# One attention and mixture-of-experts kernel: the four stages after the attention made one stage, in two halves of the batches

## The chip, the cores and the metric

The kernel runs on one core of one Trainium2 chip. The metric is the device time of one execution in microseconds (us), the lower the better. The core has five engines that work side by side and wait for each other through semaphores: TensorE (PE in the profile, with its weight loads as PEld), VectorE (DVE), ScalarE (ACT), GpSimd (POOL) and SyncE (SP), which issues most transfers (DMAs).

## The reference

```python
h = _layernorm(x) * (1 + ca) + sa              # x: 8 batches x 1024 tokens x 128
x = x + ga * attention(h)                      # per token, over its 16 heads of 8
h = _layernorm(x) * (1 + cb) + sb
logits = h @ gate_w + gate_b                   # 8 experts
top_w, top_i = jax.lax.top_k(logits, 2)
gw = softmax(top_w)
out = sum over the two experts e of a token: gw_e * (gelu(h @ w1[e] + b1[e]) @ w2[e] + b2[e])
shared = gelu(h @ ws1 + bs1) @ ws2 + bs2       # 128 -> 512 -> 128, every token
x = x + gb * (out + shared)
```

## The kernel before

`attend` computes the attention of one batch after another and stores it to DRAM as `o_scratch`. Early in it, SyncE also fills `slots_scratch` with zeros: four transfers from `zeros`, in rows of 520 bytes. Then four stages follow, each a block of its own, with a barrier between two of them.

`merge` (8 batches) turns the attention output round on TensorE (L744), multiplies it by the output projection (L751), adds the residual (`x1`, L688), takes the layer norm on VectorE, turns the normalised rows round again (L759), modulates them on ScalarE (`h2T`, L727) and multiplies by the gate (L764). GpSimd adds the bias to the residual (L666) and makes the modulated rows a second time, in row layout (L674, L678).

`dispatch` takes the two best experts of every token on VectorE (L929 to L990, one chain of small steps over all 64 token columns), counts the tokens of each expert with two matmuls, and gives each of the 16384 choices a slot, so that each expert's slots are whole blocks of 512: 39 blocks. GpSimd writes the rows to their slots, 128 rows with one indirect transfer (L842, 128 of them). TensorE meanwhile computes the shared expert for 16 strips of 512 tokens (`ups`, `downs`, `gelus`, `add`).

`experts` runs over the 39 blocks with rings of three buffers. In a block TensorE does the first layer (`ups`, L1107 to L1109: each product as three products of high and low parts, since `w1` and `x` are split in two), the transposes of the next block (`turn`, L1098) and the second layer of the block before (`downs`, L1117). ScalarE rounds `w1` to its high part (L1147) and does the gelus (L1155); VectorE makes `x_high`, `w_low`, `x_low` (L1176 to L1181) and finishes the block before (L1195 to L1202); GpSimd writes the 512 finished rows to `results_scratch` with four indirect transfers (L1084). SyncE loads `w1`, `w2` and the rows of a block when their buffers come free (`ahead`).

`combine` reads both results of every token, adds them (L1264, GpSimd), gates them and adds `x1` (L1271, L1274, VectorE), one batch after the other, four buffers deep, and stores the output.

Instructions of one engine run in the order in which they are written; nothing reorders them over a wait.

Of the kernel before, what the change touches and what calls it, by code (L numbers as in the profile page):

```python
# [36 lines left out]
BT = 512  # L37
BLOCKS = 2 * NB * S // BT + NX - 1

RING = 3  # L40

# [27 lines left out]
def attend(nc, io, scr, mod, ident, rows, gated, ps):  # L69


    with ExitStack() as ctx:
# [3 lines left out]
        zeros, zeros_p, zeroed = sb("zeros", [P, BLOCKS, E + 2]), sem("zeros_p"), sem("slots_zeroed")  # L76
# [65 lines left out]
        def _(sp):  # L142
# [10 lines left out]
            sp.dma_start(scr["mod"].rearrange("j n e -> (j n) e"), modT[:, :]).then_inc(mod_stored, 16)  # L153
            sp.wait_ge(mod_stored, 16)
# [23 lines left out]
            sp.wait_ge(zeroed, BT // P * 16)  # L178
# [3 lines left out]
        def _(pool):  # L182
# [37 lines left out]
            nc.gpsimd.memset(zeros[:, :, :], 0.0).then_inc(zeros_p, 1)  # L220
# [332 lines left out]
def merge(nc, io, scr, keep, mod, ident, ps):  # L553

    x1, h2T, h2_rows, rows, logits, bog, wog = (
        keep[k] for k in ("x1", "h2T", "h2_rows", "rows", "logits", "bo_gated", "wo_gated"))
    with ExitStack() as ctx:
        sb = lambda n, s, d=F32: ctx.enter_context(nc.sbuf_tensor("merge_" + n, s, d))  # L560
        sem = lambda n: ctx.enter_context(nc.semaphore("merge_" + n))
        gw = sb("gate_w", [P, NX])
        o = [sb(f"o{b}", [P, C, E]) for b in range(2)]
        x = [sb(f"x_in{b}", [P, C, E]) for b in range(2)]
        xb = [sb(f"x_biased{b}", [P, C, E]) for b in range(2)]
        attn, xn = sb("attnT", [P, S]), [sb(f"xn{b}", [P, C, E]) for b in range(2)]
        h2 = [sb(f"h2T{b}", [P, S]) for b in range(2)]
        scaled = sb("scaled", [P, C, E])
        now = [sb(f"now{b}", [P, 2, 1]) for b in range(2)]
        stats, mean, var = sb("stats", [P, C, 6]), sb("mean", [P, C]), sb("var", [P, C])  # L570
        tmp = [sb(f"moment_tmp{k}", [P, C])[:, :] for k in range(3)]
        std, rstd = sb("std", [P, C]), sb("rstd", [P, C])
        w_in, consts_in, seen = sem("w_in"), sem("consts_in"), sem("waits_seen")
        o_in = [sem(f"o_in{b}") for b in range(2)]
        x_in = [sem(f"x_in{b}") for b in range(2)]
        o_tr, attn_a, xb_p, proj_mm = sem("o_tr"), sem("attn_a"), sem("x_biased_p"), sem("proj_mm")
        x1_v, ln_v, var_v, std_a, xn_v, xn_tr, h2_a = (
            sem("x1_v"), sem("ln_v"), sem("var_v"), sem("std_a"), sem("xn_v"), sem("xn_tr"), sem("h2_a"))
        scaled_p, h2_rows_p = sem("scaled_p"), sem("h2_rows_p")
        logit_mm, logit_v = sem("logit_mm"), sem("logit_v")  # L580
        h2_kept = [sem(f"h2_kept{b}") for b in range(2)]
        pA, pB, pC = (flat(ps[:, 2 * j:2 * j + 2, :]) for j in range(3))
        pD = ps[:, 6, 0:C * NX]
        x_dram = io["x"].rearrange("n (p c) e -> n p c e", c=C)
        o_dram = scr["o"].rearrange("n h (r c e) -> n (h r) c e", c=C, e=E)
        block = ctx.enter_context(nc.Block())

        def steps(engine, first, second):

            def one(n, b, i, before):  # L590
                first(n, b, i)
                if before:
                    second(*before)

            one(0, 0, 0, None)
            one(1, 1, 0, (0, 0, 0))
            with engine.Fori(1, NB // 2) as i:
                one(2 * i, 0, i, (2 * i - 1, 1, i - 1))
                one(2 * i + 1, 1, i, (2 * i, 0, i))
            second(NB - 1, 1, NB // 2 - 1)  # L600

        def steps_ahead(engine, first, ahead, second, last=None):

            def one(n, b, i, before, after):
                if first:
                    first(n, b)
                if after:
                    ahead(*after)
                if before:
                    second(*before)  # L610
                if last:
                    last(n)

            ahead(0, 0, 0)
            one(0, 0, 0, None, (1, 1, 0))
            one(1, 1, 0, (0, 0, 0), (2, 0, 1))
            with engine.Fori(1, NB // 2 - 1) as i:
                one(2 * i, 0, i, (2 * i - 1, 1, i - 1), (2 * i + 1, 1, i))
                one(2 * i + 1, 1, i, (2 * i, 0, i), (2 * i + 2, 0, i + 1))
            i = NB // 2 - 1  # L620
            one(2 * i, 0, i, (2 * i - 1, 1, i - 1), (2 * i + 1, 1, i))
            one(2 * i + 1, 1, i, (2 * i, 0, i), None)
            second(NB - 1, 1, i)

        @block.sync
        def _(sp):
# [16 lines left out]
            for n in range(2):  # L643
                sp.wait_ge(x1_v, n + 1)
                load(n + 2, n)
# [715 lines left out]
```

## Time and profile before

| | |
|---|---|
| median of 3 executions | 1034.33 us (1033.35 to 1037.59) |
| the profiled execution, its own time | 1036.07 us |
| its span, first to last instruction | 1034.2 us |
| PE busy | 811.9 us, 79% |
| POOL busy | 663.2 us, 64% |
| DVE busy | 649.3 us, 63% |
| ACT busy | 303.7 us, 29% |
| mean granted TensorE clock | 0.881 of full |
| chain that ended last | the last 44 us, all in `combine` |

The busy shares are means over stages with different limits, so that the stages have to be read one by one. In the rows further down a time in a timeline is counted from the span's start; "[12.22 <-DMA x]" behind a row is the engine's idle time just before it and what ended it; in a row of windows PEclk is the granted TensorE clock, 1.00 for 2.4 GHz and 0.50 for 1.2 GHz.

### The profile page before, as it was taken

How to read it: one execution, taken by the hardware profiler on the slowest of the kernel's cores; microseconds unless marked ns; L12 is line 12 of the kernel's file. 1: busy time of each engine (PE TensorE's matmuls, PEld its weight loads, DVE VectorE, ACT ScalarE, POOL GpSimd, SP SyncE). 2: the span in 40 equal slices, each digit the busy share in tenths (PEclk: the TensorE clock that was granted, in tenths of full speed). 3: DMA queues.
4: the chain of work that ended last, by engine and by line, in shares of the span. 5: the costliest groups of instructions: out<-in, count | busy, mean ns of one | idle time of the engine just before them, and what ended most of it. 6: DMA issues, size and time to landing. Idle time of an engine off the chain costs nothing. (4 is left out here: it accounts for less than half of the span.)

```text
span 1034.2 us, 14474 instructions
## 1 busy us (share of the span) xinstructions
PE 811.9 (79%) x4705; PEld 700.8 (68%) x4705; DVE 649.3 (63%) x1179; ACT 303.7 (29%) x501; POOL 663.2 (64%) x403
## 2 busy tenths in 40 slices
PE   4895999999999982678689949206999999999700
PEld 3784788888888872678457737205999999999600
DVE  4449898999999895799672213103555555555338
ACT  3312243132432110311143414003445544455200
POOL 3967497987979863465347777770555555555653
PEclk9898899999999995766589979656999999999955
DMA  5990100101010002342121111112555555555176
GB/s 170 213 202 5 41 21 22 41 1 41 12 29 21 1 20 90 123 177 83 67 83 62 52 49 52 52 52 76 171 169 162 162 168 164 171 167 154 57 262 230
DMA packets 79504, 100.63 MB, mean 97 GB/s; under 512 B 25872, under 2 KB 52144, under 8 KB 79344
## 3 DMA queue, kind: packets, MB, share of 16 engines
q1 hardware_dynamic: 70384, 81.46, 28.0%
q0 software_dynamic: 9088, 18.76, 5.4%
q8 instruction: 18, 0.29, 0.1%
q14 instruction: 14, 0.11, 0.0%
HBM read 58.46 MB, written 37.53 MB: 93 GB/s over the span
## 5 line engine op out<-in xcount | busy, mean ns | idle before, releaser
L193 POOL TENSOR_TENSOR attend_qk_prod<-attend_qkv 128x2048 f32<-128x2048 f32 x64 | 235.2, 3702 | 68.9 <-ACT attend_qkv L263 68.9
L1084 POOL DMA_INDIRECT results_scratch<-expert_y,expert_row x156 | 149.8, 960 | 137.6 <-DVE expert_y L1202 99.5
L513 PE MATMUL ps<-attend_qk_prod,ident 128*128 128x256 f32 x1024 | 230.4, 383 | 0.0
L513 PEld LDWEIGHTS ps<-attend_qk_prod,ident 128*128 128x128 f32 x1024 | 196.0, 193 | 29.5
L842 POOL DMA_INDIRECT slots_scratch<-h_rows,slot x128 | 126.6, 989 | 64.5 <-issue 38.4
L1155 ACT ACTIVATE expert_hid<-ps,w_b 128x512 f32<-128x512 f32 x156 | 106.5, 688 | 138.5 <-PE ps L1109 138.3
L1117 PE MATMUL ps<-w_b,expert_hid 128*128 128x128 f32 x1248 | 145.6, 275 | 0.0
L1117 PEld LDWEIGHTS ps<-w_b,expert_hid 128*128 128x128 f32 x1248 | 142.4, 192 | 0.1
L382 DVE TENSOR_REDUCE attend_sums<-attend_pv_prod_dve 128x128 f32<-128x2048 f32 x48 | 107.8, 2272 | 0.0
L375 DVE TENSOR_TENSOR attend_pv_prod_dve<-ps,attend_qkv 128x2048 f32<-128x2048 f32 x48 | 107.2, 2260 | 0.0
L1176 DVE CAST expert_x_high<-ps 128x512 fp32r<-128x512 f32 x39 | 27.0, 692 | 115.0 <-PE ps L1098 115.0
L863 PEld LDWEIGHTS ps<-dispatch_w,dispatch_hid 128*128 128x128 f32 x512 | 61.1, 196 | 22.4 <-DVE dispatch_part L909 15.4
L207 POOL TENSOR_TENSOR attend_pv_prod_pool<-attend_prob_last,attend_qkv 128x2048 f32<-128x2048 f32 x16 | 65.2, 4076 | 15.1 <-ACT attend_prob_last L269 15.1
L863 PE MATMUL ps<-dispatch_w,dispatch_hid 128*128 128x128 f32 x512 | 61.3, 280 | 14.6 <-DVE dispatch_part L909 14.6
L1098 PE MATMUL ps<-ident,expert_x 128*128 128x128 f32 x156 | 24.4, 280 | 56.6 <-DMA expert_x<-slots_scratch 54.6
L263 ACT ACTIVATE attend_qkv<-ps 128x384 f32<-128x384 f32 x64 | 31.2, 489 | 127.2 <-PE ps L503 127.2
L893 ACT ACTIVATE dispatch_hid<-ps,dispatch_b 128x512 f32<-128x512 f32 x64 | 43.6, 687 | 83.4 <-PE ps L853 83.4
L522 PEld LDWEIGHTS ps<-attend_pv_prod_pool,ident 128*128 128x128 f32 x512 | 62.1, 199 | 7.8 <-POOL attend_pv_prod_pool L207 6.5
L522 PE MATMUL ps<-attend_pv_prod_pool,ident 128*128 128x128 f32 x512 | 62.5, 282 | 6.3 <-POOL attend_pv_prod_pool L207 6.3
L853 PE MATMUL ps<-h2T,dispatch_w 128*128 (+1 forms) x128 | 62.5, 634 | 5.2 <-DMA dispatch_b_rows<-in_bs 5.2
L1107 PE MATMUL ps<-expert_x_high,expert_w_high 128*128 128x512 f32 x156 | 65.2, 418 | 0.0
L1195 DVE TENSOR_TENSOR expert_biased<-ps,b_rows 128x512 f32<-128x512 f32 x39 | 27.0, 692 | 60.7 <-PE ps L1117 53.4
(155 smaller groups left out, 1196.9 us busy)
## 6 DMA issues: line engine op xcount, KB each, us to landing
slots_scratch<-attend_zeros SPq DMA_DIRECT2D x4, 2535.0 KB, 32.3
expert_x<-slots_scratch SPq DMA_DIRECT2D x39, 260.0 KB, 3.0
w_b<-in_w_pack SPq DMA_DIRECT2D x39, 258.0 KB, 2.5
w<-in_w SPq DMA_DIRECT2D x39, 256.0 KB, 2.7
combine_y<-results_scratch SPq DMA_DIRECT2D x16, 512.0 KB, 7.1
attend_x<-in_x SPq DMA_DIRECT2D x8, 512.0 KB, 4.3
o_scratch<-attend_out SPq DMA_DIRECT2D x8, 512.0 KB, 3.3
merge_o<-o_scratch SPq DMA_DIRECT2D x8, 512.0 KB, 3.5
```

Source lines behind the costliest of these rows:

```text
L193: nc.gpsimd.tensor_tensor(qk_prod[c % QK_RING][:, :, :, :], q.unsqueeze(3).to_broadcast([P, D, H, H]), kk.unsqueeze(2).to_broadcast([P, D, ...
L207: nc.gpsimd.tensor_tensor(pv_pool[:, :, :, :], pr.unsqueeze(3).to_broadcast([P, H, H, D]), val.unsqueeze(2).to_broadcast([P, H, H, D]), AL ...
L375: nc.vector.tensor_tensor(pv_dve[j][:, :, :, :], pr.unsqueeze(2).to_broadcast([P, H, D, H]), val.unsqueeze(1).to_broadcast([P, H, D, H]), ...
L382: nc.vector.tensor_reduce(sums[:, j, :].rearrange("p (q d) -> p q d", q=H), pv_dve[j][:, :, :, :], AX.X, ALU.add).then_inc(pv_sum_v, 1)
L513: last = nc.tensor.matmul(score[g][:, j, :], ident[:, :], flat(qk_prod[c % QK_RING][:, d, :, :]), start=d == 0, stop=d == D - 1)
L522: last = nc.tensor.matmul(o_acc, ident[:, :], flat(pv_pool[:, k, :, :]), start=k == 0, stop=k == H - 1)
L842: nc.gpsimd.indirect_dma_start(scr["slots"], bass.IndirectOffsetOnAxis(ap=slot[:, k, t:t + 1], axis=0), h2_rows[:, t, :], None).then_inc(s ...
L863: last = nc.tensor.matmul(down[b][:, q * E:q * E + E], hid[b][:, j, q * P:q * P + P], w2[:, j, :], start=j == 0, stop=j == HC - 1)
L1084: nc.gpsimd.indirect_dma_start(scr["results"], bass.IndirectOffsetOnAxis(ap=row[b][:, q:q + 1], axis=0), y[b][:, q, :], None).then_inc(y_s ...
L1107: nc.tensor.matmul(up[j], w_high[b][:, part], x_high[b][:, :], start=True, stop=False)
L1117: last = nc.tensor.matmul(down[b][:, q * E:q * E + E], hid[b][:, j, q * P:q * P + P], w2[b][:, j * E:j * E + E], start=j == 0, stop=j == H ...
L1155: nc.scalar.activation(hid[b][:, j, :], up[j], ACT.Gelu, bias=w2[b][:, HID + j:HID + j + 1]).then_inc(gelu_a, 1)
```

## The change

`merge`, `dispatch`, `experts` and `combine` become one block, `feed`, without barriers inside. The batches are two halves of four. Half 0 is merged and routed; while half 1 is merged, GpSimd writes the rows of half 0 to their slots and TensorE computes the shared expert of half 0 strip by strip. Then half 1 is routed, the rest of the shared expert is computed, and 78 blocks of 256 slots follow, 39 for each half (the sum of slots is that of before). The rows of half 1 are written to their slots partly before the first block, partly one by one between the results of the first 34 blocks. In the blocks of half 1 the results of half 0 are summed, one strip of 512 tokens after every fourth block (`sum_after`); the eight strips of half 1 are summed at the end, two buffers deep.

The first layer's weights of all experts stay in SBUF, loaded once. The bias of the projection is added by TensorE (a second matmul into the same sum), the row layout is made by transposing `h2T` back on TensorE, and ScalarE normalises, so that GpSimd does nothing in the merge. In `attend` the fill of the slots comes from a small host array in 26 transfers, in rows of 1040 bytes, and two of four modulation rows are broadcast instead of four. All loops of `feed` are written out; nothing in it is a loop on the chip.

```diff
-BT = 512
-BLOCKS = 2 * NB * S // BT + NX - 1
+BT = 256
+HALVES = 2
+BLOCKS = 2 * NBH * S // BT + NX - 1
+ALL = HALVES * BLOCKS
...
-            sp.wait_ge(zeros_p, 1)
-            slots = scr["slots"].rearrange("(q m p) e -> q p m e", q=BT // P, p=P)
-            for q in range(BT // P):
-                sp.dma_start(slots[q], zeros[:, :, :]).then_inc(zeroed, 16)
+            sp.dma_start(flat(blank[:, :, :]), io["blank"]).then_inc(blank_in, 16)
+            sp.wait_ge(blank_in, 16)
+            slots = scr["slots"].rearrange("(i b p q) e -> i p b (q e)", b=RING, p=P, q=Q)
+            for i in range(ALL // RING):
+                sp.dma_start(slots[i], blank[:, :, :]).then_inc(blanked, 16)
...
+        FIRST_SUM = BLOCKS + 5
+        sum_after = {FIRST_SUM + 4 * u: u for u in range(HS)}
...
+            def load_w2(m):
+                b = m % RING
+                if m >= RING:
+                    sp.wait_ge(ebiased_v, m - RING + 1)
+                e = sp.value_load(block_expert[0:1, m:m + 1], min_val=0, max_val=NX - 1)
+                sp.dma_start(w2[b][:, :], io["w2_pack"][bass.ds(e, 1)].rearrange("o p k -> p (o k)")).then_inc(w2_in[b], 16)
...
+            for m in range(ALL):
+                if m + 2 < ALL:
+                    if m + 2 == BLOCKS:
+                        sp.wait_ge(block_v, 2)
+                    load_w2(m + 2)
+                if m + RING < ALL:
+                    load_ex(m + RING)
+                if m in sum_after:
+                    load_results(sum_after[m])
+                if m - 3 in sum_after:
+                    store(sum_after[m - 3])
+            for u in range(HS, STRIPS):
+                load_results(u)
+                if u > HS:
+                    store(u - 1)
...
+            scatter(1, range(AHEAD))
+            for m in range(ALL):
+                results(m)
+                if m < BETWEEN:
+                    scatter(1, [AHEAD + m])
+                if m - 2 in sum_after:
+                    add(sum_after[m - 2])
...
+            for n in range(NB + 1):
+                later = n >= NBH
+                if n not in (NBH, NB):
+                    for r in range(2):
+                        project(2 * n + r)
+                        if n + 1 < NB:
+                            turn_o(2 * n + 2 + r)
+                    if later:
+                        shared_ups(2 * (n - NBH))
+                if n > 0:
+                    for r in range(2):
+                        turn_xn(2 * n - 2 + r)
+                    if later and n not in (NBH, NB):
+                        shared_downs(2 * (n - NBH))
+                    for r in range(2):
+                        route(2 * n - 2 + r)
...
+                elif later:
+                    shared_ups(2 * (n - NBH) + 1)
+                    shared_downs(2 * (n - NBH) + 1)
+            for u in range(HS + 2, STRIPS):
+                shared_ups(u)
+                shared_downs(u)
...
+            for m in range(1, ALL):
+                expert_ups(m)
+                if m + 1 < ALL:
+                    turn_ex(m + 1)
+                expert_downs(m - 1)
...
+                if n < NB:
+                    normalise(n)
+                if later and n not in (NBH, NB):
+                    gelus(2 * (n - NBH) + 1)
...
+                    if later and n > NBH:
+                        add(2 * (n - NBH))
+                    if n > 0 and n != NBH:
+                        for r in range(2):
+                            keep_rows(2 * n - 2 + r)
+                    scales(n)
+                    if later and n > NBH:
+                        add(2 * (n - NBH) + 1)
...
+            for m in range(ALL):
+                if m + 1 < ALL:
+                    prepare(m + 1)
+                if m > 0:
+                    finish(m - 1)
+                if m - 3 in sum_after:
+                    sum_up(sum_after[m - 3])
```

In the new code `turn_o`, `project`, `turn_xn` and `route` are the merge's TensorE steps for a strip of 512 tokens (u); `keep_o`, `modulate` and `normalise` are ScalarE's and `join`, `aggregate`, `scales` and `keep_rows` VectorE's. `sum_up(u)` waits until GpSimd's `add(u)` has added the two results, then gates the sum and adds `x1`.

Three places in the order of instructions follow. First TensorE in the shared expert. Before, in `dispatch`, L853 is the first layer of a strip (four matmuls), L863 the second (sixteen), and both belong to one loop in which the first layer of a strip stands ahead of the second layer of the strip before it:

```order
L853 MATMUL ps<-h2T,dispatch_w1 128x512 x4
L871 MATMUL ps<-dispatch_total,upper 128x8
L872 MATMUL ps<-dispatch_total,dispatch_ones 128x8
L853 MATMUL ps<-h2T,dispatch_w1 128x512 x4
L863 MATMUL ps<-dispatch_w2,dispatch_hid0 128x128 x16
```

Now, in the step n = 5 (the merge of batch 5, with strips 2 and 3 of the shared expert; L849 is the first layer, L857 the second, L825 `turn_xn`, L833 and L838 `route`):

```order
L849 MATMUL ps<-feed_h2T2,feed_ws1 128x512 x4
L825 MATMUL ps<-ident,feed_space 128x128 x8
L857 MATMUL ps<-feed_ws2,feed_space 128x128 x16
L833 MATMUL ps<-feed_gate_w,feed_h2T8 128x8 x4
L838 MATMUL ps<-ident,feed_h2T8 128x128 x4
L833 MATMUL ps<-feed_gate_w,feed_h2T9 128x8 x4
L838 MATMUL ps<-ident,feed_h2T9 128x128 x4
L849 MATMUL ps<-feed_h2T3,feed_ws1 128x512 x4
L857 MATMUL ps<-feed_ws2,feed_space 128x128 x16
```

The second layer of a strip now stands right behind its own first layer (strip 3), and the merge's steps stand between the strips. Second, ScalarE in the same step; L978 are the gelus of the shared expert, L960 `modulate`, L965 and L969 `normalise`, ACT_TABLE_LOAD a change of the function table (before, the gelus of `dispatch` follow each other without one):

```order
L978 ACTIVATE feed_space<-ps,feed_bs1 128x512 x4
L960 ACTIVATE feed_h2T8<-ps,mod 128x512
L960 ACTIVATE feed_h2T9<-ps,mod 128x512
L965 ACT_TABLE_LOAD
L965 ACTIVATE feed_std<-feed_moment,feed_eps 128x8
L969 ACTIVATE feed_space<-feed_x1,feed_offset,feed_rstd 128x128 x8
L978 ACT_TABLE_LOAD
L978 ACTIVATE feed_space<-ps,feed_bs1 128x512 x4
```

The gelus of the second strip of a step stand behind the normalisation. Third, VectorE in the blocks. Before, in `experts`:

```order
L1195 TENSOR_TENSOR expert_biased0<-ps,b2_rows0 128x512
L50 REGISTER_ALU
L1199 CAST expert_row0<-expert_target0 128x4
L1202 TENSOR_SCALAR expert_y0<-expert_biased0,expert_weight0 128x128 x4
L1175 REGISTER_ALU
L1176 CAST expert_x_high0<-ps 128x512
L1179 TENSOR_TENSOR expert_w1_low0<-w1_0,expert_w1_high0 128x512
L1181 TENSOR_TENSOR expert_x_low0<-ps,expert_x_high0 128x512
```

Now, where a sum falls due (block 46 has just been finished, L1199 and L1201 are `sum_up(0)`):

```order
L1188 TENSOR_TENSOR feed_biased1<-ps,feed_b2_rows1 128x256
L1192 CAST feed_row1<-feed_meta1 128x2
L1194 TENSOR_TENSOR feed_space<-feed_biased1,feed_meta1 128x256
L1199 TENSOR_TENSOR feed_space<-feed_space,mod_rows 128x512
L1201 TENSOR_TENSOR feed_space<-feed_space,feed_x1 128x512
L1172 TENSOR_LOAD feed_block_expert
L1172 ISA x2
L1175 CAST feed_x_high1<-ps 128x256
```

And GpSimd at the same place (L773 are the results of one block, two indirect transfers; the last row of L773 ahead of L782 is block 46; L782 is `add(0)`):

```order
L773 DMA results_scratch<-feed_space,feed_row0 17152x128 x2
L773 DMA results_scratch<-feed_space,feed_row1 17152x128 x2
L773 DMA results_scratch<-feed_space,feed_row2 17152x128 x2
L773 DMA results_scratch<-feed_space,feed_row0 17152x128 x2
L773 DMA results_scratch<-feed_space,feed_row1 17152x128 x2
L782 TENSOR_TENSOR feed_space<-feed_space 128x512
L773 DMA results_scratch<-feed_space,feed_row2 17152x128 x2
```

VectorE's two new instructions stand behind the last result of block 46 (L1194) and ahead of the preparation of the block after next; GpSimd's addition stands behind the two transfers of that same result.

## Rows read from the trace of the kernel before

**Rows 1.** The page's head, and of its part 2 the data rate in 40 slices.

```profile
span 1034.2 us, 14474 instructions
...
GB/s 170 213 202 5 41 21 22 41 1 41 12 29 21 1 20 90 123 177 83 67 83 62 52 49 52 52 52 76 171 169 162 162 168 164 171 167 154 57 262 230
```

**Rows 2.** Timeline, attention, SP and DVE: start, us, engine, line, what.

```profile
18.16 41.95 SPq L161 DMA_DIRECT2D slots_scratch<-attend_zeros  x4
...
79.98 1.65 DVE L328 BATCH_NORM_STATS2 attend_stats<-attend_x 128x6 f32<-128x128 f32 x8 [12.22 <-DMA attend_x<-in_x]
```

**Rows 3.** Windows: us, busy of PE, PEld, DVE, ACT, POOL, PEclk, DMA share, GB/s.

```profile
405.00:510.00 105.00, 70.99 (x384) 66.77 (x384) 78.65 (x220) 22.02 (x26) 56.41 (x24) 0.65 0.36 127
```

**Rows 4.** Groups of instructions by line and form: busy, mean ns, idle before.

```profile
L60 DVE TENSOR_TENSOR merge_moment_tmp<-merge_stats 128x8 f32<-128x8 f32 x8 | 14.3, 1787 | 0.0
...
L893 ACT ACT_TABLE_LOAD x1 | 1.3, 1283 | 0.0
...
L1264 POOL TENSOR_TENSOR combine_out<-combine_y 128x1024 f32<-128x1024 f32 x8 | 21.7, 2726 | 20.6 <-DMA combine_y<-results_scratch 12.0 <-DMA out<-combine_out 8.6
```

**Rows 5.** Timeline, dispatch: the first and the last of 128 scatters, the next stage.

```profile
529.64 1.82 POOL L842 DMA_INDIRECT slots_scratch<-h_rows,slot  x1 [24.10 <-DVE slot L977]
...
695.63 0.96 POOL L842 DMA_INDIRECT slots_scratch<-h_rows,slot  x1 [0.30 <-issue]
703.63 1.29 SPq L1041 DMA_DIRECT2D expert_x<-slots_scratch  x3
```

**Rows 6.** Timeline of one block of 512, experts, all engines, most rows left out.

```profile
856.82 0.48 PE L1107 MATMUL ps<-expert_x_high,expert_w_high 128*128 128x512 f32 x1
...
858.02 0.33 SPq L776 DMA_DIRECT2D w_b<-in_w_pack  x1
...
859.68 0.60 PE L1098 MATMUL ps<-ident,expert_x 128*128 128x128 f32 x4
...
860.11 3.74 PE L1117 MATMUL ps<-w_b,expert_hid 128*128 128x128 f32 x32
860.31 0.69 DVE L1176 CAST expert_x_high<-ps 128x512 fp32r<-128x512 f32 x1 [1.54 <-PE ps L1098]
...
861.52 0.69 DVE L1181 TENSOR_TENSOR expert_x_low<-ps,expert_x_high 128x512 fp32r<-128x512 f32 x1
...
863.60 0.48 PE L1107 MATMUL ps<-expert_x_high,expert_w_high 128*128 128x512 f32 x1
```

**Rows 7.** Timeline, the end of experts: last result scatter, first transfer of combine.

```profile
983.10 0.96 POOL L1084 DMA_INDIRECT results_scratch<-expert_y,expert_row  x1 [0.30 <-issue]
989.86 7.97 SPq L1244 DMA_DIRECT2D combine_y<-results_scratch  x10
```

**Rows 8.** Timeline, merge: the last constant's transfer, one batch's projection at full clock.

```profile
412.68 0.61 SPq L642 DMA_DIRECT2D ids<-in_token_ids  x1
...
421.89 2.02 PE L751 MATMUL ps<-wo_gated,merge_attnT 128*128 128x128 f32 x16 [1.20 <-ACT merge_attnT L721]
```

**Rows 9.** DMA issues: KB each, median us from issue to landing.

```profile
expert_x<-slots_scratch SPq DMA_DIRECT2D x39, 260.0 KB, 3.0
...
ids<-in_token_ids SPq DMA_DIRECT2D x1, 32.0 KB, 5.5
```

**Rows 10.** Timeline, attention, ACT: the eight normalisations of a batch.

```profile
178.13 3.18 ACT L245 ACTIVATE attend_x<-attend_x,attend_offset,attend_rstd 128x128 f32<-128x128 f32 x8
```

**Rows 11.** Timeline, dispatch, PE: one strip of the shared expert at full clock.

```profile
575.50 3.60 PE L853 MATMUL ps<-h2T,dispatch_w 128*128 x8
...
578.93 3.73 PE L863 MATMUL ps<-dispatch_w,dispatch_hid 128*128 128x128 f32 x32
```

**Rows 12.** Timeline, dispatch, PE: a pause and the first layer behind it.

```profile
522.53 0.54 PE L871 MATMUL ps<-dispatch_total,upper 128*128 128x8 f32 x2 [4.75 <-DVE dispatch_total L950]
...
523.34 6.71 PE L853 MATMUL ps<-h2T,dispatch_w 128*128 128x512 f32 x8
```

**Rows 13.** Window behind that pause, columns as in rows 3.

```profile
523.00:529.40 6.40, 6.40 (x10) 2.84 (x10) 5.82 (x23) 1.93 (x3) 0.00 (x0) 0.50 0.00 0
```

More of the change, by code:

```diff
@@ L550, in _, with feed @@
             steps(pe, batch)
-def merge(nc, io, scr, keep, mod, ident, ps):
-    x1, h2T, h2_rows, rows, logits, bog, wog = (
-        keep[k] for k in ("x1", "h2T", "h2_rows", "rows", "logits", "bo_gated", "wo_gated"))
+def feed(nc, io, scr, mod, ident, rows, gated, ps):
+    STRIPS, SC, W = 2 * NB, C // 2, S // 2
+    HS = STRIPS // HALVES
+    RH = HS + 2
     with ExitStack() as ctx:
[L560 to L583, printed above, removed]
@@ new lines, in feed @@
+        w2 = ring("w2_b1_", [P, HID + HC], RING)
+        b2 = ring("b2_rows", [P, E], RING)
+        ex = ring("ex", [P, Q, ROW], RING)
+        x_high, x_low = (ring(n, [P, BT], RING, F32R) for n in ("x_high", "x_low"))
+        meta, row = ring("meta", [P, Q, 2], RING), ring("row", [P, Q], RING, I32)
+        three = lambda ap, c: ap.rearrange("p (c e) -> p c e", c=c)
+        with ExitStack() as early:
+            merged = early.enter_context(nc.sbuf_tensor("feed_merged", [P, 4 * S], F32))
+            o = [three(merged[:, b * S:b * S + S], C) for b in range(2)]
+            xin = [three(merged[:, (2 + b) * S:(3 + b) * S], C) for b in range(2)]
@@ L584, in merge @@
+        ex_tr = ps[:, 7, 0:BT]
         x_dram = io["x"].rearrange("n (p c) e -> n p c e", c=C)
+        out_dram = io["out"].rearrange("n (p c) e -> n p c e", c=C)
         o_dram = scr["o"].rearrange("n h (r c e) -> n (h r) c e", c=C, e=E)
+        slots = scr["slots"].rearrange("(m p q) e -> m p q e", p=P, q=Q)
+        tokens = scr["results"][SPARE:SPARE + 2 * NB * S].rearrange("(k n p c) e -> k n p c e", k=2, n=NB, p=P)
         block = ctx.enter_context(nc.Block())
[L588 to L623, printed above, removed]
+        chunks = lambda u: slice((u % 2) * SC, (u % 2) * SC + SC)
@@ new lines, in _ @@
+            sp.wait_ge(block_v, 1)
+            for m in range(2):
+                load_w2(m)
+            for m in range(RING):
+                load_ex(m)
+            for m in range(ALL):
[9 more added lines that the diff above has]
+                    store(sum_after[m - 3])
@@ new lines, in _ @@
+            pool.wait_ge(slot_v, 1)
+            scatter(0, range(2 * TH))
+            pool.wait_ge(slot_v, 2)
+            BETWEEN = BLOCKS - 5
+            AHEAD = 2 * TH - BETWEEN
+            scatter(1, range(AHEAD))
[5 more added lines that the diff above has]
+                    add(sum_after[m - 2])
+            for u in range(HS, STRIPS):
+                add(u)
@@ L1277, in block_kernel @@
+            for u in range(HS + 1, STRIPS):
+                add(u)
+            dve.wait_ge(w1_in, NX * 16)
+            prepare(0)
+            for m in range(ALL):
+                if m + 1 < ALL:
[4 more added lines that the diff above has]
+                    sum_up(sum_after[m - 3])
+            finish(ALL - 1)
+            for u in range(HS, STRIPS):
+                sum_up(u)
 def block_kernel(nc, io, out):
```

1095 lines of the change are left out of this document (516 added, 579 removed).

## The prediction

> **What bounds the kernel now.** I read the page first [rows 1]: no engine is busy over 80% of the span, so the stages have to be read apart. Then windows, timelines and groups, stage by stage. In the attention (to 403) the reader should see that the fill of the slots holds SyncE's queue for 41.95 us and that a batch of x lands so late that VectorE waits 12.22 us [rows 2]; the rest of that stage stays as it is. The merge [rows 3] has VectorE busy 78.65 us of 105, part of it not its own work: an addition of 8 elements takes 1.79 us in the mean [rows 4], because it stands beside GpSimd's tensor work; TensorE's granted clock is 0.65. The dispatch is a chain of 24.1 us on VectorE, then 128 scatters by GpSimd at (695.63 - 529.64)/127 = 1.31 us, and 8 us from the last to the next stage's first transfer [rows 5]; TensorE's shared expert lies under them. The experts are TensorE's: a block of 512 takes 863.60 - 856.82 = 6.78 us, and first layer, transposes and second layer follow without a gap [rows 6]. The end is serial: from the last scatter at 983.1 to 1034.2 there are 51 us [rows 1, 7].
>
> So scatters (128 x 1.31 = 168 us) and the end (51) look like the prize, and the reader might expect 100 us. I work out what takes their place.
>
> **Attention: about -8.** The fill has the same 10 MB. The 40 slices show 213 and 202 GB/s while it runs [rows 1]: 10.4 MB then take some 50 us. At that rate x comes 3 us earlier (1 MB less of modulation rows goes ahead of it); if rows twice as long remove the wait, 12. I take 8, nearer the upper end, since twice as few pieces move. Cost 0 elsewhere.
>
> **Merge of half 0: to 470.** TensorE's first projection now waits for all constants: the last is issued at 412.68 and takes 5.5 us [rows 8, 9], so 418.2, less 8: 410.2. A strip is 4.4 us of TensorE at full clock: 1.4 for projection and bias (16 records, a whole batch, take 2.02 [rows 8], and four bias products more), three times 0.6 for transposes (four: 0.60 [rows 6]), 1.0 for the gate. The loop that closes over a batch, with instructions of 0.7 on VectorE or ScalarE for 512 columns (0.69 [rows 6]): two transposes and two modulations 3.2, the routes with their copies 4.5, scales 0.5, eight normalisations 3.18 [rows 10]: 11.2 at full clock, 17.2 at half. I take 13.3 (below the middle, as TensorE has little idle time in it now). First batch 10, three loops 40, last routes 10: 470. Before, a batch took 105 / 8 = 13.1, so half 0 gains nothing.
>
> **Half 1 beside the shared expert: to 612.** A strip of the shared expert is 3.60 + 3.73 [rows 11], 7.2 us overlapped. In step n = 4 TensorE has two strips, then must wait for VectorE's routing of half 0 (about 14 us for half the width of the 24.1-us chain, an `add` of 2.3 inside it, the counts late behind the first layers): joins start some 21 us after the last route, a pause of 7, and the step ends at +28. In steps 5 to 7 TensorE's work is 8.7 + 14.3 = 23 us. Walking through the order: the second strip's third product waits for a gelu, that gelu for a table load (1.28 [rows 4]) behind eight normalisations (3.18), these for `scales`, `keep_rows` and the last route. That is 0.8 + 0.5 + 3.2 + 1.3 + 0.7 = 6.5 us less two products of 0.86: a pause of 4.9. With 1.2 before the second route (`add` stands ahead of `keep_rows`), 1.1 each at the second projection and the modulations, 1.0 ahead of the second layer, a step is 32.8; step 5 is 3 longer, as ScalarE is still normalising batch 4.
>
> Now the clock. The row is a pause of 4.75 us in the dispatch, behind which eight records take 6.71 [rows 12] against 3.60 elsewhere [rows 11], and the granted clock is 0.50 over 6.4 us [rows 13]: 3.4 us lost. I charge 3.4 for each of the four long pauses. 470 + 31 + 39 + 2 x 36 = 612. GpSimd's 64 scatters, 84 us, are hidden in it.
>
> **Rest of the shared expert: to 691.** Eight strips, first and second layer no longer overlapped: 3.5 + 0.9 for the last gelu + 3.7 = 8 each, 8 more for routes and routing: 72; then `add` and `prepare` of block 0, 4; first block alone, 3. The second block starts at 691 (before, that stage issued its first transfer at 703.63 [rows 5]).
>
> **Blocks: 266 + 8 + 36 + 16.** Halving a block halves its TensorE time: 3.39. Its loads get half the time. SyncE issues `w2` 1.20 us after the block's first product [rows 6]; now a register load stands between, then `w2`, the bias rows and, 1.5 us behind the finished sum, the next rows, which take 3.0 to land [rows 9]. Sum to load to transposes (0.3), second layer (1.8), latency and sum (0.6): 7.2 us, once in two blocks, so 3.6; the rows are half as large, so it may be 3.4. I take 3.5 (ends 3.4 and 3.9, the latter if the landing grows by 0.6): 76 x 3.5 = 266. In the first 34 blocks GpSimd has three scatters, 3.8 us, against 3.5; its ring lets it lag by 6 us; rows of half 1 come late by about as much: 8 together.
>
> The sums are not hidden. `sum_up` stands behind the last result of a block on VectorE, and waits for GpSimd's addition, which stands behind that result's two transfers. VectorE stands still for 0.3 + 2 x (0.96 + 0.30) [rows 7] + an addition of 512 columns (under half of 2.73 [rows 4], as VectorE is still meanwhile: 1.2) = 4.0 us, then does two instructions (1.4), and only then prepares the block that TensorE needs: x_high to the end of x_low is 861.52 + 0.69 - 860.31 = 1.9 for 512 [rows 6], 1.4 now. Slack there is 0.9, so TensorE pauses 4.5 us, eight times: 36. Below it there is no lower end that a row would give: an engine's order is fixed. After each pause the clock may fall: nothing or 3.4 each; I take 2, for eight 16.
>
> The Trainium skill ("TensorE: Matmul & The Clock Gate", section "Loop structure matters more than you think") says that waits between bursts of matmuls send TensorE back to its lower rate. By that rule all eight pauses pay, 27 in place of 16, and the time would be 1071. The pause in [rows 12] agrees with it.
>
> 691 + 326 = 1017.
>
> **End: 1060.** Last second layer 5 (clear of the ring), result 1.0, scatters and landing 4.5: the sums of half 1 start at 1027.5. Eight strips, two buffers: load 4, add 1.2 to 2.4 beside VectorE, two instructions, and the next load waits in SyncE's queue behind a store: 7.2 us for two strips, 4 x 7.2 + 4 = 33. So half the data of before, but in a shallower ring: 38 us in place of 51. 1060.5, against the profiled span of 1034.2; the median of the runs is 1034.33, the span to 0.1, so I give **1060** without a correction.
>
> **The rivals.** *The clock holds* (faster): pauses of 5 us leave it at 2.4 GHz, and the merge loops at 11.2. Saved: 6 in half 0, 14 in half 1, 16 in the blocks, 36: 1024. For it: the trace prices one such pause only, and two products of 8 columns stood behind that one; against: that they took the low rate nonetheless [rows 12, 13]. It decides only if 31 of the 36 are saved (1029 is 0.5% below). *The sums find cover* (faster): if VectorE had its result out so early that GpSimd is done in time, 52 fall away: 1008. Against: GpSimd's addition cannot start before the result that VectorE has just written. *Transfers hold the blocks* (slower): landing of 3.6 in place of 3.0, from scatters, sums and more small pieces on the same queues, gives 3.9 a block, 76 x 0.4 = 30 more: 1090. For it: three transfers in the queue ahead of TensorE's transposes and no more spare time; against: bytes per us about as before.
>
> **How the numbers follow.** Forecast (pauses paid about half) 0.55, its own range 1038 to 1080; clock holds 0.15 (1024); sums covered 0.07 (1008); transfers 0.15 (1090 and more); between forecast and the faster cases 0.08 (1029 to 1039). The other unknowns: attention -4 to +5, loops of half 0 -6 to +12, the end 4 either way. 1015 to 1098 leaves 2 in 10 out. About 0.5% is what a measurement of this kernel can tell from no change: faster 0.22, same 0.10, slower 0.68.
>
> **What would show it.** Attention: the wait at L328 shrinks to a few us. Half 0: loops of 11 to 15 us. Steps 5 to 7: a pause of TensorE near 5 us behind the normalisations, 33 to 37 a step. Blocks: 3.4 to 3.6 apart, every fourth of half 1 longer by 4 to 8, with VectorE idle on GpSimd's addition ahead of L1199. End: 30 to 36 us of sums. I am wrong if the clock stays at 1.00 through these pauses, if steps are under 30 us, or if blocks stand 3.8 apart.

## The result and the profile after

The changed kernel takes 1080.13 us (median of 4, 1075.65 to 1085.04), the kernel before 1034.37: ratio 1.0438, 95% interval 1.0378 to 1.0497. It is slower, as forecast, by 46 us where 26 were predicted; 1080 lies inside the stated range of 1015 to 1098. Its profiled execution took 1075.65 us. The page's head, and of its part 2 the granted clock and the data rate in 40 slices, for [rows 1]:

```profile
span 1073.8 us, 16076 instructions
...
PE 852.6 (79%) x5305; PEld 739.8 (69%) x5305; DVE 652.9 (61%) x1309; ACT 389.0 (36%) x788; POOL 607.6 (57%) x390
...
PEclk9999999999999857689988999999999999899965
...
GB/s 156 336 51 40 1 40 40 1 39 23 16 20 1 20 145 138 98 25 124 50 63 10 6 53 23 125 169 157 161 158 152 146 172 151 140 167 151 142 112 137
```

TensorE has the same share of the span as before (79%), VectorE and GpSimd less, and only ScalarE more (36% against 29%), far from full; the mean granted clock is higher (0.919 against 0.881). So neither explains the loss. The windows show it by stage (columns as in [rows 3]): merge of half 0, one step of half 1, the rest of the shared expert, the blocks of half 0, the blocks with sums, the end.

```profile
400.50:455.20 54.70, 42.89 (x257) 39.86 (x258) 22.74 (x96) 25.10 (x53) 0.00 (x0) 0.72 0.38 127
...
488.00:521.70 33.70, 24.02 (x131) 16.68 (x131) 7.28 (x27) 17.98 (x32) 24.63 (x28) 0.90 0.30 85
...
594.50:662.70 68.20, 60.33 (x327) 39.90 (x325) 30.75 (x76) 25.95 (x37) 29.48 (x30) 1.00 0.09 30
...
675.00:837.00 162.00, 139.67 (x1173) 134.40 (x1171) 90.67 (x273) 82.60 (x195) 112.03 (x114) 1.00 0.58 157
...
862.00:1025.00 163.00, 125.10 (x944) 120.77 (x943) 81.67 (x232) 67.59 (x153) 71.28 (x71) 0.92 0.50 147
1025.00:1073.80 48.80, 0.25 (x3) 0.06 (x1) 14.74 (x19) 0.00 (x0) 14.50 (x12) 0.54 0.41 134
```

In the blocks of half 0 TensorE runs at full clock and still idles 14% of the time; in those of half 1 it idles 23%, at a clock of 0.92. The last block is finished (its L1188) at 1025.4, where the kernel before issued its last result at 983.1 [rows 7].

The fill and x in the attention, for [rows 2] (SyncE and VectorE): the fill holds the queue 28.48 us, not 41.95, and the wait of 12.22 us is gone.

```profile
24.26 28.48 SPq L171 DMA_DIRECT2D slots_scratch<-attend_blank  x26
...
65.81 1.63 DVE L337 BATCH_NORM_STATS2 attend_stats<-attend_x 128x6 f32<-128x128 f32 x8
```

Two blocks of half 0, timeline, for [rows 6]. L1188 is the first addition of a finished block on VectorE; L684, L685 and L695 are SyncE's `w2`, bias rows and slot rows; L866 are the transposes of those rows, L887 a second layer.

```profile
711.69 0.42 DVE L1188 TENSOR_TENSOR feed_biased<-ps,feed_b_rows 128x256 f32<-128x256 f32 x1 [0.35 <-PE ps L887]
...
712.86 0.33 SPq L684 DMA_DIRECT2D feed_w_b<-in_w_pack  x1
...
713.38 0.33 SPq L685 DMA_DIRECT2D feed_b_rows<-in_b  x1
...
713.81 0.37 SPq L695 DMA_DIRECT2D feed_ex<-slots_scratch  x1
...
717.27 0.41 PE L866 MATMUL ps<-ident,feed_ex 128*128 128x128 f32 x2 [0.42 <-DMA feed_ex<-slots_scratch]
...
717.51 1.95 PE L887 MATMUL ps<-feed_w_b,feed_space 128*128 128x128 f32 x16
...
719.57 0.42 DVE L1188 TENSOR_TENSOR feed_biased<-ps,feed_b_rows 128x256 f32<-128x256 f32 x1 [0.35 <-PE ps L887]
```

Read it as a loop: a finished block (711.69) frees a buffer of `w2`, SyncE issues `w2`, the bias rows and, third, the slot rows (713.81); these land at 717.27, TensorE transposes them and only then does the second layer, and the block after next is finished at 719.57. 7.88 us for two blocks, 3.94 each.

A sum, same columns:

```profile
887.51 0.43 DVE L1194 TENSOR_TENSOR feed_space<-feed_biased,feed_meta 128x256 f32<-128x256 f32 x1
...
888.21 0.96 POOL L773 DMA_INDIRECT results_scratch<-feed_space,feed_row  x1 [2.54 <-DVE feed_space L1194]
...
889.47 0.96 POOL L773 DMA_INDIRECT results_scratch<-feed_space,feed_row  x1 [0.30 <-issue]
...
890.46 1.28 POOL L782 TENSOR_TENSOR feed_space<-feed_space 128x512 f32<-128x512 f32 x1
891.77 0.69 DVE L1199 TENSOR_TENSOR feed_space<-feed_space,mod_rows 128x512 f32<-128x512 f32 x1 [3.84 <-POOL feed_space L782]
...
894.67 0.36 PE L876 MATMUL ps<-feed_x_high,feed_w_high 128*128 128x256 f32 x1 [3.26 <-DVE feed_w_low L1177]
...
897.10 2.80 PE L887 MATMUL ps<-feed_w_b,feed_space 128*128 128x128 f32 x16
```

VectorE stands still 3.84 us for two scatters and an addition, TensorE 3.26. The second layer behind takes 2.80 us where it takes 1.95 elsewhere, and the window shows why:

```profile
896.70:900.20 3.50, 3.50 (x23) 3.50 (x23) 1.62 (x5) 1.16 (x3) 0.96 (x1) 0.69 0.89 247
```

### The profile page after: what moved, and what is told of

It reads as the page before. It is cut to its first block, busy times and chain, and to the rows that moved or that the text cites. A ratio compares the mean times of both kernels' runs of the same rounds, so it can differ in the third digit from the quotient of the medians.

```text
span 1073.8 us, 16076 instructions
## 1 busy us (share of the span) xinstructions
PE 852.6 (79%) x5305; PEld 739.8 (69%) x5305; DVE 652.9 (61%) x1309; ACT 389.0 (36%) x788; POOL 607.6 (57%) x390
## 4 chain that ended last, share of the span: by engine, by line
PE 28%; DMA 10%; issue 6%; DVE 6%; ACT 5%; POOL 4%; SPq 3%; DVEq 0%; POOLq 0%; ACTq 0%
DMA feed_ex<-slots_scratch 9%; PE ps L887 7%; PE ps L857 6%; PE ps L849 5%; POOL results_scratch L773 3%; ACT feed_space L969 2%; PE ps L833 1%; PE ps L866 1%; POOL feed_space L782 1%; PE ps L876 1%; ACT feed_space L978 1%; PE ps L815 1%; PE ps L878 1%; DMA feed_space<-results_scratch 1%; PE ps L877 1%
## 5 line engine op out<-in xcount | busy, mean ns | idle before, releaser
L773 POOL DMA_INDIRECT results_scratch<-feed_space,feed_row x156 | 155.5, 997 | 167.4 <-DVE feed_space L1194 137.2
L765 POOL DMA_INDIRECT slots_scratch<-feed_h_rows,feed_slot x128 | 125.5, 981 | 190.2 <-DVE feed_slot L1159 151.9
L999 ACT ACTIVATE feed_space<-ps,feed_w_b 128x256 f32<-128x256 f32 x312 | 125.0, 475 | 193.7 <-DMA feed_b_rows<-in_b 105.0
L887 PE MATMUL ps<-feed_w_b,feed_space 128*128 128x128 f32 x1248 | 155.6, 279 | 0.0
L887 PEld LDWEIGHTS ps<-feed_w_b,feed_space 128*128 128x128 f32 x1248 | 149.8, 197 | 0.1
L876 PE MATMUL ps<-feed_x_high,feed_w_high 128*128 128x256 f32 x312 | 97.1, 311 | 32.6 <-DVE feed_w_low L1177 27.0
L878 PE MATMUL ps<-feed_x_high,feed_w_low 128*128 128x256 f32 x312 | 91.1, 292 | 0.0
L877 PE MATMUL ps<-feed_x_low,feed_w_high 128*128 128x256 f32 x312 | 91.1, 292 | 0.0
L876 PEld LDWEIGHTS ps<-feed_x_high,feed_w_high 128*128 128x128 f32 x312 | 61.9, 199 | 34.6 <-DVE feed_w_low L1177 32.3
L849 PE MATMUL ps<-feed_h2T,feed_ws 128*128 128x512 f32 x128 | 71.1, 685 | 14.2 <-ACT feed_space L978 14.2
L857 PEld LDWEIGHTS ps<-feed_ws,feed_space 128*128 128x128 f32 x512 | 61.5, 200 | 20.8 <-issue 19.2
L857 PE MATMUL ps<-feed_ws,feed_space 128*128 128x128 f32 x512 | 63.7, 285 | 10.0 <-ACT feed_space L978 10.0
```

Of the source, the lines that this page charges most:

```text
L765: nc.gpsimd.indirect_dma_start(scr["slots"], bass.IndirectOffsetOnAxis(ap=slot[h][:, k, t:t + 1], axis=0), h2_rows[h][:, t, :], None).then ...
L773: nc.gpsimd.indirect_dma_start(scr["results"], bass.IndirectOffsetOnAxis(ap=row[b][:, q:q + 1], axis=0), y[b][:, q, :], None).then_inc(y_s ...
L849: nc.tensor.matmul(up[j % 2], ws1[:, j * P:j * P + P], h2T[u % RH][:, :], start=True, stop=True).then_inc(up_mm, 1)
L857: last = nc.tensor.matmul(down[:, q * E:q * E + E], hid[u % 2][:, j, q * P:q * P + P], ws2[:, j, :], start=j == 0, stop=j == HC - 1)
L876: nc.tensor.matmul(eup[j], w_high[b][:, cols], x_high[b][:, :], start=True, stop=False)
L877: nc.tensor.matmul(eup[j], w_high[b][:, cols], x_low[b][:, :], start=False, stop=False)
```

## The experiments

Each ratio is to the kernel before, run on the same chip as the experiment, where it took 1036.8 to 1037.5 us. The changed kernel's 1080 comes from another chip, where the kernel before took 1034.4, so a difference to 1080 is uncertain by some 3 us. Blocks are counted from 1 here; an interval is the time from one finished block (L1188) to the next.

**Rows first.** SyncE's loop over the blocks:

```diff
+                if m + RING < ALL:
+                    load_ex(m + RING)
                 if m + 2 < ALL:
...
                     load_w2(m + 2)
-                if m + RING < ALL:
-                    load_ex(m + RING)
```

> SyncE issues the rows of block m+3 ahead of the second-layer weights of block m+2 instead of behind them; nothing else changes. Theory A: a block of half 0 takes 4.1 us because the rows stand in SyncE's queue behind a wait for a finished sum, so that sum, issue, landing, transposes and second layer form a loop of 7.9 us for two blocks. Then blocks fall to 3.4 to 3.5 where no sum is due, the wait of the transposes for the rows (36 us in all) goes to under 8, and the time falls by 30 to 38 us, to 1040 to 1048. Rival B: the transfers themselves are too slow (3.4 us to land, whatever their order), then blocks stay at 3.9 or more and the time within 10 us. Rival C: the gelus' wait for the bias rows (105 us in all) is what holds a block; then it stays above 3.8 as well, since those loads now stand further behind.

1057.01 us, ratio to before 1.019 (1.017 to 1.021): 23 less than the changed kernel, not 30. The first 13 intervals between blocks are 3.43 us in the mean (4.03 in the changed kernel), so A holds and B and C fall there. The group of the transposes, busy, mean ns, idle before (the changed kernel has 36.3 there):

```profile
L866 PE MATMUL ps<-ident,feed_ex 128*128 128x128 f32 x156 | 31.8, 288 | 3.7 <-DMA feed_ex<-slots_scratch 3.7
```

Behind the 13th, intervals are 3.4 to 4.4, in the mean 3.89 up to the 36th, and the 37th is 7.9, where the first rows of half 1 are due. GpSimd's timeline there has no gap but its own 0.3 us; two results (L773) and one row batch of half 1 (L765) take 3.78 us a block:

```profile
749.82 0.96 POOL L765 DMA_INDIRECT slots_scratch<-feed_h_rows,feed_slot  x1 [0.30 <-issue]
751.08 0.96 POOL L773 DMA_INDIRECT results_scratch<-feed_space,feed_row  x1 [0.30 <-issue]
752.34 0.96 POOL L773 DMA_INDIRECT results_scratch<-feed_space,feed_row  x1 [0.31 <-issue]
753.60 0.96 POOL L765 DMA_INDIRECT slots_scratch<-feed_h_rows,feed_slot  x1 [0.30 <-issue]
```

Blocks 46 to 77 gain next to nothing (5.21 to 5.18 in the mean): they are held by the sums.

**Sum one block later**, on VectorE and for the store:

```diff
-                if m - 3 in sum_after:
-                    sum_up(sum_after[m - 3])
+                if m - 4 in sum_after:
+                    sum_up(sum_after[m - 4])
```

> VectorE's two instructions of a sum, and the store, stand one block later; GpSimd's addition stays where it is. Theory: the eight long blocks (7.5 us, and 5.4 behind each) come from VectorE standing still until GpSimd has done two scatters and the addition. Then the stall before the sum falls from 4 us to under 0.5, the long blocks to about 4.5, the next ones to 4.2, and the time falls by 8 x 4.5 = 36 to 8 x 6 = 48 us, to 1030 to 1045. Rival: one block is not enough cover, because blocks then get shorter and GpSimd lags; the stall halves only, 16 to 24 us less.

1056.73 us, ratio 1.017 (1.013 to 1.021): 23 less, not 36. The waits for GpSimd ahead of L1199 fall from 56.0 to 25.7 us, all of it at the end; the 7.5 is gone. But the mean of the intervals from block 46 to 77 falls only from 5.21 to 4.50: the pauses had let the loads catch up, and without them these blocks run into the same slow loads as those of half 0.

**Both.** 

> Both edits. If the two causes are separate, the savings add: 66 to 86 us less than the changed kernel, 990 to 1014, which is faster than the kernel before. If they overlap (a pause for a sum lets the loads catch up, so that part of the gain of the one is the gain of the other), 1015 to 1035.

1023.36 us, ratio 0.986 (0.985 to 0.988): 57 less, more than 23 + 23: each edit alone had run into the other's wait. The blocks from 46 on are at 4.04. What is left at a sum is a wait that no semaphore shows: a copy of four elements on VectorE, 0.16 us elsewhere, lasts until GpSimd's addition ends:

```profile
966.69 1.95 DVE L1182 COPY feed_meta<-feed_ex 128x4 f32<-128x4 f32 x1
967.29 1.30 POOL L782 TENSOR_TENSOR feed_space<-feed_space 128x512 f32<-128x512 f32 x1
```

Six of the eight sums in the blocks show this, the other two a subtraction (L1177) of 2.4 to 2.5 instead of 0.68.

**The fill in rows of 520 bytes.**

```diff
-            slots = scr["slots"].rearrange("(i b p q) e -> i p b (q e)", b=RING, p=P, q=Q)
+            slots = scr["slots"].rearrange("(i b p q) e -> i q p b e", b=RING, p=P, q=Q)
             for i in range(ALL // RING):
-                sp.dma_start(slots[i], blank[:, :, :]).then_inc(blanked, 16)
+                for q in range(Q):
+                    sp.dma_start(slots[i, q], blank[:, :, q * ROW:q * ROW + ROW]).then_inc(blanked, 16)
...
```

> The fill of the slots in rows of 520 bytes in 52 transfers instead of 1040 bytes in 26, same bytes; the rest is the changed kernel. Theory: the length of the rows took the wait for x away (the fill ran at over 330 GB/s against 213 before). Then the fill takes about 42 to 48 us again, VectorE waits 6 to 12 us for x in the attention, and the time grows by 6 to 12 us. Rival: it was the modulation rows, 1 MB less ahead of x, or the fill's source; then the time stays within 4 us.

1090.95 us, 10.8 more. SyncE's queue and VectorE's wait:

```profile
24.60 48.87 SPq L172 DMA_DIRECT2D slots_scratch<-attend_blank  x52
...
81.72 1.64 DVE L338 BATCH_NORM_STATS2 attend_stats<-attend_x 128x6 f32<-128x128 f32 x8 [14.86 <-DMA attend_x<-in_x]
```

The first projection of the merge starts at 415.9 instead of 400.5: the length of the rows, with twice the transfers, is worth up to 15 us there. That it is the length and not the number of transfers is shown by the kernel before, which has rows of 520 bytes in only 4 transfers. The data rate during the fill is the last number of each window (before, the changed kernel, this run):

```profile
30.00:55.00 25.00, 20.92 (x90) 17.99 (x90) 14.04 (x10) 7.15 (x14) 24.73 (x7) 0.86 1.24 207
...
30.00:50.00 20.00, 15.92 (x71) 13.77 (x70) 7.58 (x6) 6.34 (x13) 20.00 (x6) 0.91 1.09 334
...
30.00:70.00 40.00, 35.92 (x175) 30.72 (x173) 22.57 (x14) 10.15 (x20) 32.90 (x10) 0.96 1.25 199
```

**Rows of half 1 earlier** (on top of both): `BETWEEN = 16` in place of `BLOCKS - 5`. 

> On top of both edits, GpSimd writes 48 instead of 30 batches of half 1's rows ahead of the first block, and 16 instead of 34 between blocks. Theory: with rows first, blocks 14 to 36 take 3.8 instead of 3.4 us because GpSimd has three scatters a block (3 x 1.27), and block 37 takes 7.5 because the last rows of half 1 come late. Then these blocks take 3.4 to 3.5 and the long one goes: 9 + 4 = 13 us less than with both edits alone, 1007 to 1014. Rival: the 3.8 comes from traffic on the transfer queues, which stays; then under 4 us less.

1007.48 us: 16 less than with both; the mean of the first 39 intervals falls from 3.82 to 3.55 and the 7.5 is gone, so GpSimd's count of scatters bound these blocks. In the profiled executions that is 10.5 us. Another 6.4 stand at the end of the span (42.5 us instead of 48.9 behind the last block), where the edit does nothing: GpSimd's closing DRAIN, the instruction with which it ends the block (L568), lasts 2.53 us here and 10.61 with both edits, where the execution ends with it. Duration in ns and start, with both edits and here:

```profile
L568 POOLq DRAIN  x1: 10612/10612/10612, 1010.3 to 1010.3; - x1
...
L568 POOLq DRAIN  x1: 2528/2528/2528, 998.8 to 998.8; - x1
```

Why it differs is not shown.

**The addition on VectorE** (on top of both): `add` goes from GpSimd's program to VectorE's, and the three instructions stand behind three blocks:

```diff
-                if m - 4 in sum_after:
-                    sum_up(sum_after[m - 4])
+                for back, piece in ((2, sum_both), (3, sum_gate), (4, sum_plus)):
+                    if m - back in sum_after:
+                        piece(sum_after[m - back])
```

> On top of both edits, VectorE does the addition of the two results itself, and the three instructions of a sum stand behind three blocks following each other; GpSimd adds nothing. Theory: the trace with both edits shows a 4-element copy of VectorE that lasts 1.95 us and ends with GpSimd's addition, so a sum costs VectorE 1.8 of standing beside it and 1.4 of its own; taken over in three pieces of 0.7 it fits into VectorE's idle time. Then the mean of blocks 46 to 77 falls from 4.04 to 3.5 to 3.65 us, 12 to 16 us less, the end within 4 us: 1005 to 1014. Rival: the sums' loads (512 KB each) hold those blocks; then their mean stays above 3.9 and the time within 5 us.

1005.49 us: 18 less, about the time expected, but not where. The profiled execution is the slowest of the four (1011.20). In it blocks 46 to 77 only go from 4.04 to 3.97, so the theory fails for them; the end shrinks from 48.9 to 37.6. Of these 11.3 us, 5.6 are GpSimd's DRAIN, which ended 5.6 us behind the last store with both edits and is over long before the end when GpSimd adds nothing; the rest are faster sums. Some additions now wait for their own data:

```profile
864.93 0.69 DVE L1190 TENSOR_TENSOR feed_space<-feed_space 128x512 f32<-128x512 f32 x1 [1.45 <-DMA feed_space<-results_scratch]
```

The rival, the sums' 512 KB of loads, fits these waits; that it is the whole reason was not tried.

**Four buffers at the end, shared expert overlapped** (on top of both). The sums of half 1 use the space of the finished blocks as two more buffers; and

```diff
+            shared_ups(HS + 2)
             for u in range(HS + 2, STRIPS):
-                shared_ups(u)
+                if u + 1 < STRIPS:
+                    shared_ups(u + 1)
                 shared_downs(u)
```

> On top of both edits, the eight sums at the end have four buffers instead of two, and in the last six strips of the shared expert the first layer of a strip stands ahead of the second layer of the strip before. Theory: the end is a loop of two buffers (8.4 us for two strips), and a strip of the shared expert waits 0.87 us for its last gelu and 0.3 to 0.4 more at its start. Then the end falls from 49 to 34 to 38 us, the six strips from 8.4 to 7.3 us each: 18 to 21 less, 1002 to 1006. Rival for the end: it is the adding, not the buffers; then 6 to 9 us less in all.

1006.32 us: 17 less. From the last finished block to the end it is 36.9 us instead of 48.9; last route to the last strip 62.8 instead of 68.2.

**All of these.** 

> All these edits together: rows first, sums later and wholly on VectorE, 48 rows batches early, four buffers at the end, the shared expert overlapped. If the causes are separate, 1023 less 13, 14 and 19: 975 to 982. If one hides another, 985 to 1000.

990.21 us, ratio 0.956 (0.954 to 0.958): one hides part of another. The first block is ready 7 us earlier, while GpSimd's 48 batches ahead end when they did, so results queue up: the mean of the first 39 intervals is 3.71, not 3.55.

**The batches spread:**

```diff
-            BETWEEN = 16
+            BETWEEN = 22
...
-                if m < BETWEEN:
-                    scatter(1, [AHEAD + m])
+                if m % 3 < 2 and m < 33:
+                    scatter(1, [AHEAD + 2 * (m // 3) + m % 3])
```

> All edits, but 42 batches of half 1's rows ahead of the first block and the other 22 spread over the first 33 blocks, two in every three. Theory: what is left of the long blocks early in the stage (mean of the first 39 intervals 3.71 us with all edits) is GpSimd's queue: 48 batches ahead end after the first block is ready, so results lag. Spread out, GpSimd needs 8 x 1.27 = 10.2 us for three blocks, just under 3 x 3.42; the mean falls to 3.45 to 3.5, 8 to 10 us less than all edits, near 980. Rival: other traffic makes them long; then within 3 us of 990.

981.10 us, the mean 3.45: as expected, GpSimd's queue again.

**Gelus ahead of the normalisation** (on top): in ScalarE's loop `gelus(2 * (n - NBH) + 1)` stands ahead of `normalise(n)`. 

> On top of that, ScalarE does the gelus of the second strip of a step ahead of the normalisation of the batch, in the three steps of half 1. Theory of the prediction: the pause of TensorE ahead of that strip's third product (3.3 to 4.6 us) comes from those gelus standing behind normalisations and a table load, and the lower clock behind it costs up to 3.4 more. Then the pause falls under 1 us and a step from 33 to 36.5 down to 28 to 31: 9 to 16 us less than the spread alone. Rival: the pause only moves, since the next projection and transposes wait for the later normalisation: within 4 us.

970.89 us, ratio 0.935 (0.932 to 0.938): 10 less. Steps 5 to 7 go from 104.7 to 88.9 us together, 4 of it given back in the step behind. In the changed kernel the second strip's first layer stops for ScalarE's table load behind the normalisations:

```profile
511.47 1.28 ACT L978 ACT_TABLE_LOAD   x1
...
513.51 2.08 PE L849 MATMUL ps<-feed_h2T,feed_ws 128*128 128x512 f32 x2 [3.26 <-ACT feed_space L978]
```

With the new order its eight records run without a stop, here and in the next step:

```profile
509.16 5.40 PE L851 MATMUL ps<-feed_h2T,feed_ws 128*128 128x512 f32 x8
...
538.85 3.85 PE L851 MATMUL ps<-feed_h2T,feed_ws 128*128 128x512 f32 x8
```

The 5.40 us, and 5.29 in the third step, lie partly at 1.2 GHz (granted clock 0.50 from 508.99 to 512.40), the 3.85 at 2.4 GHz: without the long pause the clock still falls in two of the three steps.

## Why the prediction was right in sign and short by 20 us

By the median it is short by 20 us; the profiled execution, the fastest of the four, shows 13 of them. The stages of the prediction against its trace (1060.5 against the span of 1073.8):

| | predicted | measured | off |
|---|---|---|---|
| first projection starts | 410.2 | 400.5 | -9.7 |
| from there to the last route of half 0 | 59.8 | 54.7 | -5.1 |
| steps 4 to 7 | 142 | 134.6 | -7.4 |
| rest of the shared expert, to the second block | 79 | 81.8 | +2.8 |
| second block to the last result | 331 | 353.8 | +22.8 |
| last result to the end | 38.5 | 48.4 | +9.9 |

*Attention.* The term was -8, with 12 as the case that longer rows take the wait away: they did. About 5 us more of the 9.7 lie elsewhere ahead of the first projection (with short rows and a longer wait than before it still starts at 415.9, not at 418); that was not taken apart.

*Merge of half 0 and the steps.* The mechanism holds wait by wait: ahead of the second strip's third product 3.26, 3.38 and 4.59 us (predicted 4.9), ahead of the second routes 1.22 to 1.25 (1.2), ahead of the second layer 0.87 (1.0), ahead of the joins of step 4 5.54 (7). The loops of half 0 take (455.2 - 420.8)/3 = 11.5 us, not 13.3, at a mean granted clock of 0.70: their length was put too high, not their clock too low. The last experiment takes the ScalarE pause away, and most of the time with it. The clock was charged to the pauses alone, 3.4 us each. The two products behind a pause take 1.6 to 1.9 us longer than at full clock (3.49 and 3.78 against 1.88), and behind the last one the second layer takes 2.1 longer (5.88 against 3.74). But the clock had been at 0.50 ahead of the first pause too, from 506.3 to 509.8, and it falls in two of the three steps without the pause. Some of the written sums do not add up: a strip's parts give 4.2, not 4.4, the loop's 11.4, not 11.2, the pause 4.8, not 4.9, the step about 32.3, not 32.8; that explains none of the misses.

*Blocks, without sums.* This is the step that failed: "I take 3.5". By the prediction's own sign it was wrong here, with blocks more than 3.8 apart. The loop sum, load, transposes, second layer is the one written there, but it takes 7.88 us and not 7.2 for two blocks, above all because the rows land 3.46 us after their issue, not 3.0, and the first 39 intervals are 4.15 in the mean. So the rival *transfers hold the blocks* (3.9) came true, at a chance of 0.15. Its reason was not the traffic that I gave, though: with the same traffic and the rows issued ahead of `w2`, the first 13 blocks take 3.43. It was the place of the rows in SyncE's queue, behind a wait that has nothing to do with them. Below that lies the second term, GpSimd's three scatters a block: I charged 8 us for their lag and the wait at half 1; with 18 of the 34 batches between the blocks moved ahead of them, the first 39 intervals, the long one among them, became 10.5 us shorter.

*Sums.* Right in place and size: a stall of 3.84 predicted as 4.0, TensorE's pause 3.26 and the block 4.1 longer (4.5), the next one 2.0 longer (2). That group of four blocks takes 20.6 us against 4 x 3.42, 6.9 x 8 = 55 where 52 stood. The granted clock falls to 0.50 behind each of the eight pauses (the window shown has 0.69 in the mean), so the rivals *the clock holds* and *the sums find cover* are out. What the sum of the parts missed is that the pause also covers part of the slow loads, which the second experiment showed.

*End.* The first addition comes 9.6 us after the last result (9.5 predicted), and from there to the landing of the last store it is 32.8 us, where 29 were predicted. Two strips take 8.0 to 9.4, not 7.2: VectorE's second instruction lasts 1.63 to 1.77 us beside GpSimd's addition, and the next load stands behind the store in SyncE's queue:

```profile
1035.00 3.10 POOL L782 TENSOR_TENSOR feed_space<-feed_space 128x512 f32<-128x512 f32 x2 [5.39 <-DMA feed_space<-results_scratch]
...
1037.02 1.63 DVE L1201 TENSOR_TENSOR feed_space<-feed_space,feed_x 128x512 f32<-128x512 f32 x1
...
1043.06 1.26 POOL L782 TENSOR_TENSOR feed_space<-feed_space 128x512 f32<-128x512 f32 x1 [4.95 <-DMA feed_space<-results_scratch]
```

The largest part of the 9.9 us is in no term of the prediction. SyncE has seen the last store land by 1067.8 and reaches its own closing DRAIN at 1068.0, but GpSimd's DRAIN, which starts with its last addition, lasts 10.79 us, to 1073.6, and the execution ends with it: 6.0 us. Duration in ns and start:

```profile
L568 POOLq DRAIN  x1: 10788/10788/10788, 1062.8 to 1062.8; - x1
...
L568 SPq DRAIN  x1: 7/7/7, 1068.0 to 1068.0; - x1
```

In the kernel before GpSimd's last DRAIN was over 7.8 us ahead of the end. What it waits for is not shown.

So the stages up to step 7 took 22 us less than I had counted, and those behind it 35 more: that the whole came within 13 us is in part luck. The new stage need not be slower: with five orders of instructions put right, one addition moved and two more buffers it takes 971 us, 6.5% less than the kernel before.

## What to carry to other kernels

When a block is halved, every queue in the loop has to be walked through again: a load that waits for nothing may stand behind one that waits for the newest result, and then latency, not work, sets the period. Before an engine waits for another's sum, count what that other has in its queue ahead of it, and put the consumer one round later. Two edits that each take away half of what they should may hide each other; run them together before giving either up. And look at what ends the execution last: here it was an engine's closing instruction, behind all the work.

## What the runs showed of the hardware

The fill of 10.4 MB moved at 334 GB/s in pieces of 1040 bytes, and in pieces of 520 bytes at 199 GB/s (52 transfers) and 207 GB/s (4 transfers, in the kernel before). The Trainium skill ("DMA: Bandwidth & Descriptors", section "Specifications") gives 512 bytes as the least size of a transfer for line rate. By these rows pieces of 520 bytes, just above that size, moved at three fifths of the rate of pieces of 1040.

A VectorE instruction of four elements took 1.95 us beside GpSimd's addition. The Trainium skill ("SBUF — State Buffer", section "SBUF: two separate sides") says that GpSimd and some of VectorE's instructions share a pair of ports under an exclusive lock, held for a whole instruction by the one that starts first. The trace agrees in the end of the copy, 0.05 us after the addition's in all six cases; it does not in the start, which the profile puts 0.60 us ahead of the addition's. Beside scatters of GpSimd small casts and copies of VectorE took 0.16 to 0.35 us.

GpSimd's closing DRAIN lasted 10.6 to 10.9 us in the changed kernel and in five of the six experiments in which GpSimd made the last additions, and 2.53 us in the sixth; with the long ones the execution ended 5.6 to 6.0 us after the last store had landed.
